# Slot weights at dispatch and eviction, and accumulating scatters into the residual rows

**Profiler page.** How to read it: one execution, slowest core, us unless ns; L and a number is a source line. 1 busy time by engine, 2 the same in 40 slices (tenths; PEclk the granted TensorE clock), 3 DMA queues, 4 the chain that set the end, 5 groups by cost and what they waited for, 6 DMA issues and landing times.

```text
span 684.5 us, 9034 instructions
## 1 busy us (share of the span) xinstructions
PE 633.3 (93%) x3367; PEld 522.9 (76%) x3368; DVE 373.9 (55%) x601; ACT 204.2 (30%) x324; POOL 186.4 (27%) x226
## 2 busy tenths in 40 slices
PE   3799999989999978899999999999999999996945
PEld 2688778868999856788888888888888888885831
DVE  7999477679654468623323422422423423365967
ACT  2466645537333415610111111111111111103241
POOL 5633674136554344120020020020020020025212
PEclk9999999899999998999999999999999999998987
DMA  6031252627474656202001001001010010220006
GB/s 216 33 123 71 89 186 78 230 69 271 143 258 129 256 197 235 92 1 62 0 4 59 1 9 52 0 17 44 0 28 33 0 48 14 70 87 28 16 2 123
DMA packets 28830, 57.75 MB, mean 84 GB/s; under 512 B 3348, under 2 KB 8230, under 8 KB 28664
## 3 DMA queue, kind: packets, MB, share of 16 engines
q1 hardware_dynamic: 24456, 43.86, 18.7%
q0 software_dynamic: 4336, 13.37, 6.4%
HBM read 39.66 MB, written 17.56 MB: 84 GB/s over the span
## 4 chain that ended last, share of the span: by engine, by line
PE 78%; DVE 8%; DMA 4%; issue 4%; ACT 3%; POOL 2%; SPq 0%; DVEq 0%; POOLq 0%; ACTq 0%
PE bank L1453 73%; PE bank L1467 2%; DMA wc_raw<-wc_in 1%; PE bank L1704 1%; DMA bias<-bias_in 1%; DVE oh_rows L969 1%; PE bank L1505 1%; DVE qtmp_x L1373 1%; DVE oh_cols L969 1%; DMA mixed<-y_dram 1%; PE bank L1733 1%; DVE xq L1378 1%; DVE stats L925 1%; ACT xh L720 1%; ACT wc_hi L708 1%
## 5 line engine op out<-in xcount | busy, mean ns | idle before, releaser
L1453 PE MATMUL bank<-c_hi,AT 128*128 128x512 f32 x448 | 176.0, 393 | 0.0
L1453 PE MATMUL bank<-c_lo,AT 128*128 128x512 f32 x448 | 175.5, 392 | 0.0
L708 ACT ACTIVATE c_hi<-b,degs 128x512 fp32r<-128x512 f32 x56 | 40.5, 724 | 259.5 <-DVE b L1290 259.2
L1290 DVE SCALAR_TENSOR_TENSOR b<-bank,degs,b 128x512 f32<-128x512 f32 x56 | 42.0, 750 | 120.9 <-PE bank L1453 116.9
L1453 PE MATMUL bank<-wc_hi,xT_hi 128*128 128x512 f32 x256 | 101.3, 396 | 2.2 <-DVE xT_lo L931 2.0
L1453 PE MATMUL bank<-wc_lo,xT_hi 128*128 128x512 f32 x256 | 100.5, 393 | 0.0
L1453 PE MATMUL bank<-wc_hi,xT_lo 128*128 128x512 f32 x256 | 100.4, 392 | 0.0
L1453 PEld LDWEIGHTS bank<-c_hi,AT 128*128 128x128 f32 x448 | 85.0, 190 | 17.6
L1453 PEld LDWEIGHTS bank<-c_lo,AT 128*128 128x128 f32 x448 | 84.8, 189 | 17.6
L611 POOL TENSOR_TENSOR wc_lo<-wc_raw,wc_hi 128x2048 fp32r<-128x2048 f32 x6 | 27.6, 4606 | 251.2 <-ACT wc_hi L708 251.2
L1285 DVE TENSOR_TENSOR b<-bank,b 128x512 f32<-128x512 f32 x56 | 38.6, 689 | 89.1 <-PE bank L1453 89.0
(11 more groups left out here) (251 smaller groups left out, 1036.5 us busy)
## 6 DMA issues: line engine op xcount, KB each, us to landing
exp_raw<-w_in SPq DMA_DIRECT2D x16, 512.0 KB, 5.9
wc_raw<-wc_in SPq DMA_DIRECT2D x8, 1024.0 KB, 5.4
at_dram<-at_stage SPq DMA_DIRECT2D x16, 256.0 KB, 2.2
AT<-at_dram SPq DMA_DIRECT2D x8, 512.0 KB, 5.8
mixed<-y_dram SPq DMA_DIRECT2D x16, 256.0 KB, 5.5
x<-x_in SPq DMA_DIRECT2D x8, 256.0 KB, 6.9
x_dram<-xrows SPq DMA_DIRECT2D x8, 256.0 KB, 2.0
x_spill<-x SPq DMA_DIRECT2D x8, 256.0 KB, 4.0
```

What stands on the lines that cost most here:

```text
L708: nc.scalar.activation(out_ap, in_ap, ACT.Copy, scale=scale).then_inc(done, 1)
L1290: return nc.vector.scalar_tensor_tensor(bs[i][:, m, :], bank[4 + m % banks][:, :], degs[:, factor, m:m + 1], bs[i][:, m, :], ALU.mult, ALU ...
L1453: return nc.tensor.matmul(out_ap, lhsT, rhs, start=start, stop=stop)
```

**Starting point.**

| | us |
|---|---|
| time, median of 3 runs | 687.25 (683.76 to 689.24) |
| profiled execution, own time | 686.26 |
| span of the profile | 684.5 |
| PE busy | 633.3 (93%) |
| DVE busy | 373.9 (55%) |
| ACT busy | 204.2 (30%) |
| POOL busy | 186.4 (27%) |
| first gather by slots issued, last scatter issued | 147.4, 243.8 |
| first product of the next layer | 260.1 |

**Reference program.**

```python
def _L0_ffn_ref(x, Wg, bg, W1, b1, W2, b2, Ws1, bs1, Ws2, bs2):
    S, B, D, F, E, K = (1024, 2, 512, 256, 8, 2)
    gate_logits = jnp.einsum('sbd,de->sbe', x, Wg) + bg
    weights, selected = jax.lax.top_k(gate_logits, K)
    weights = jax.nn.softmax(weights.astype(jnp.float32), axis=-1)
    onehot = jax.nn.one_hot(selected, E, dtype=weights.dtype)
    comb = jnp.einsum('sbk,sbke->sbe', weights, onehot)
    h = jax.nn.relu(jnp.einsum('sbd,edf->sbef', x, W1) + b1)
    y = jnp.einsum('sbef,efd->sbed', h, W2) + b2
    out = jnp.einsum('sbe,sbed->sbd', comb, y)
    hs = jax.nn.relu(jnp.einsum('sbd,df->sbf', x, Ws1) + bs1)
    shared = jnp.einsum('sbf,fd->sbd', hs, Ws2) + bs2
    out = out + 1.0 / K * shared
    return out
...
x = x + _L0_gnn_ref(_layernorm(x, axis=-1), edge_index, L0_gnn_weight, L0_gnn_bias)
x = x + _L0_ffn_ref(_layernorm(x, axis=-1)[None], ...)[0]
x = x + _L1_gnn_ref(_layernorm(x, axis=-1), edge_index, L1_gnn_weight, L1_gnn_bias)
x = x + _L1_ffn_ref(_layernorm(x, axis=-1)[None], L1_ffn_weight)[0]
```

**Patch.** The weight of each slot is now found with the slots: the two softmax weights are computed before the ranks are read, cut into three bf16 parts that sum to the fp32 value, spread over the blocks and carried to the slots by 16 further small matmuls. The eviction of a block multiplies by the slot's weight. `y_dram` has one row per row of `x`, and 128 spare rows for empty slots. Its rows are first filled with `x` (with the shared part for the first four row blocks); each scatter adds to them, and waits until the scatter before it has landed. At the end each row block is loaded once: the first four straight into `x`, the last four into `summed`, to which DVE adds half of the shared expert's output. Some loads and the split of the next layer's weights are placed elsewhere in their queues.

```diff
-        to_row = at("to_row", [P, BLKS], U32, 203)
-        from_row = at("from_row", [P, BLKS], U32, 203.125)
+        row = at("row", [P, BLKS], U32, 203)
+        slot_weight = at("slot_weight", [P, BLKS], F32, 203.125)
...
-        mixed = [at(f"mixed{c}", [P, NB, D], F32, U + 48 + 16 * c) for c in range(TOP)]
+        summed = at("summed", [P, NB, D], F32, U + 48)
...
-        y_dram = nc.dram_tensor("y_dram", [TOP * N + BLKS * P, D], F32, kind="Internal").ap()
+        x_dram = nc.dram_tensor("x_dram", [N + P, D], F32, kind="Internal").ap()
+        y_dram = nc.dram_tensor("y_dram", [N + P, D], F32, kind="Internal").ap()
...
+            sp.wait_ge(rows_stored, 16 * (NB + 1))
+            sp.wait_ge(gcn_kept, NB)
+            sp.dma_start(y_dram[N:N + P, :], x[:, NB - 1, :]).then_inc(sums_begun, 16)
+            for m in (*range(EARLY, NB), *range(EARLY)):
+                if m < EARLY:
+                    sp.wait_ge(x_summed, m + 1)
+                sp.dma_start(y_dram[m * P:(m + 1) * P, :], x[:, m, :]).then_inc(sums_begun, 16)
             sp.wait_ge(xb_turned, PARKED)
             sp.wait_ge(exp_hi_done, 4)
             load_expert(5)
+            sp.wait_ge(slots_done, 2)
             load_expert(7)
...
             for m in range(NB):
-                for c in range(TOP):
-                    sp.dma_start(mixed[c][:, m, :], y_dram[c * N + m * P:c * N + (m + 1) * P, :]).then_inc(x_ld[m], 16)
+                to = x if m < EARLY else summed
+                sp.dma_start(to[:, m, :], y_dram[m * P:(m + 1) * P, :]).then_inc(x_ld[m], 16)
...
             def scatter(b):
                 pool.wait_ge(yb_kept, b + 1)
-                nc.gpsimd.indirect_dma_start(y_dram, bass.IndirectOffsetOnAxis(to_row[:, b:b + 1], 0), yb[:, b % YS, :], None).then_inc(scattered[b % YS], 16)
+                if b:
+                    pool.wait_ge(scattered[(b - 1) % YS], 16 * ((b - 1) // YS + 1))
+                else:
+                    pool.wait_ge(sums_begun, 16 * (NB + 1))
+                nc.gpsimd.indirect_dma_start(y_dram, bass.IndirectOffsetOnAxis(row[:, b:b + 1], 0), yb[:, b % YS, :], None,
+                                             compute_op=ALU.add).then_inc(scattered[b % YS], 16)
...
             expert_hi(2)
+            act.wait_ge(topdiff, 1)
+            nc.scalar.activation(pair[:, 1, :], pair[:, 0, :], ACT.Exp).then_inc(topexp, 1)
             hidden(2)
             hidden(3)
-            act.wait_ge(topdiff, 1)
-            nc.scalar.activation(pair[:, 1, :], pair[:, 0, :], ACT.Exp).then_inc(topexp, 1)
...
-                if m == 4:
+                if m == 3:
                     cheb_hi(1, 1)
...
+            def shared_half(m):
+                dve.wait_ge(shared_done, m + 1)
+                dve.wait_ge(sums_begun, 16 * (NB + 1))
+                nc.vector.tensor_scalar(x[:, m, :], bank[SHARED_BANKS[m % EARLY]][:, :], 0.5, None, ALU.mult).then_inc(x_summed, 1)
...
+            dve.wait_ge(topexp, 1)
+            link(nc.vector.tensor_scalar(pair[:, 2, :], pair[:, 1, :], 1.0, None, ALU.add))
+            link(nc.vector.reciprocal(pair[:, 3, :], pair[:, 2, :]))
+            link(nc.vector.tensor_tensor(pair[:, 4, :], pair[:, 1, :], pair[:, 3, :], ALU.mult))
+            rest = pair[:, 3:5, :].rearrange("p c m -> p (c m)")
+            for n in range(3):
+                link(nc.vector.tensor_copy(weight_bits[:, :, n], rest))
+                if n < 2:
+                    link(nc.vector.tensor_tensor(weight_rest[:, n, :], rest, weight_bits[:, :, n], ALU.subtract))
+                    rest = weight_rest[:, n, :]
             dve.wait_ge(ranked, 1)
...
-            link(nc.vector.scalar_tensor_tensor(to_row[:, :], idf[:, 0, :], 1.0, idf[:, 1, :], ALU.subtract, ALU.add))
-            nc.vector.tensor_scalar(from_row[:, :], to_row[:, :], N - 1, None, ALU.bitwise_and).then_inc(ids_ready, 1)
+            nc.vector.scalar_tensor_tensor(row[:, :], idf[:, 0, :], 1.0, idf[:, 1, :], ALU.subtract, ALU.add).then_inc(slots_ready, 1)
...
+            nc.vector.tensor_tensor(in_blk_weight[:, :, :, :], in_blk[:, :, :].rearrange("p j (q b) -> p j q b", q=1).broadcast_to(by_bits),
+                                    weight_bits[:, :, :].rearrange("p j (q b) -> p j q b", b=1).broadcast_to(by_bits), ALU.mult).then_inc(onehots_ready, 1)
...
+            dve.wait_ge(slots_done, 2)
+            bits = bank[2][:, 2 * BLKS:5 * BLKS].rearrange("p (q b) -> p q b", q=3)
+            link(nc.vector.tensor_copy(slot_weight[:, :], bits[:, 2, :]))
+            link(nc.vector.tensor_tensor(slot_weight[:, :], bits[:, 1, :], slot_weight[:, :], ALU.add))
+            nc.vector.tensor_tensor(slot_weight[:, :], bits[:, 0, :], slot_weight[:, :], ALU.add).then_inc(slots_ready, 1)
...
-                nc.vector.tensor_copy(yb[:, b % YS, :], bank[1 + b % 2][:, :]).then_inc(yb_kept, 1)
+                if b == 0:
+                    dve.wait_ge(slots_ready, 2)
+                nc.vector.tensor_scalar(yb[:, b % YS, :], bank[1 + b % 2][:, :], slot_weight[:, b:b + 1], None, ALU.mult).then_inc(yb_kept, 1)
...
             for m in range(EARLY, NB):
-                shared_out(m)
+                shared_half(m)
...
                 if m < NB:
-                    dve.wait_ge(x_ld[m], 16 * (1 + TOP))
-                    dve.wait_ge(x_summed, m + 1)
-                    for c in range(TOP):
-                        last = nc.vector.scalar_tensor_tensor(x[:, m, :], mixed[c][:, m, :], pair[:, 3 + c, m:m + 1], x[:, m, :], ALU.mult, ALU.add)
-                        if c == 0:
-                            link(last)
-                    last.then_inc(x_summed, 1)
-                    dve.wait_ge(x_summed, NB + m + 1)
+                    dve.wait_ge(x_ld[m], 32)
+                    if m >= EARLY:
+                        dve.wait_ge(x_summed, m + 1)
+                        nc.vector.tensor_tensor(x[:, m, :], summed[:, m, :], x[:, m, :], ALU.add).then_inc(x_summed, 1)
+                        dve.wait_ge(x_summed, NB + m - EARLY + 1)
                     ln_stats(2, m, x[:, m, :])
...
-                if m in (NB - 2, NB - 1):
-                    cheb_lo(1, m - NB + 2)
+                if m in (NB, NB + 1):
+                    cheb_lo(1, m - NB)
...
+            pe.wait_ge(onehots_ready, 2)
+            for j in range(CHUNKS):
+                last = mm(bank[2][:, 2 * BLKS:5 * BLKS], oh_slot[:, j // 2, :, j % 2], in_blk_weight[:, j, :, :].rearrange("p q b -> p (q b)"),
+                          j == 0, j == CHUNKS - 1)
+            last.then_inc(slots_done, 1)
```

More of the change, by code:

```diff
@@ L264, in build @@
         moved = at("moved", [1, BLKS], F32, T + 11.25)
+        weight_bits = at("weight_bits", [P, CHUNKS, 3], BF16, T + 11.375)
+        weight_rest = at("weight_rest", [P, 2, CHUNKS], F32, T + 11.5)
+        in_blk_weight = at("in_blk_weight", [P, CHUNKS, 3, BLKS], BF16, T + 11.625)
         wc_hi = [at(f"wc_hi{i}", [P, KD, D], F32R, U + (0, 96)[i]) for i in range(2)]
@@ L290, in build @@
         at_dram = nc.dram_tensor("at_dram", [P, NB, N], F32, kind="Internal").ap()
-        x_dram = nc.dram_tensor("x_dram", [N, D], F32, kind="Internal").ap()
-        y_dram = nc.dram_tensor("y_dram", [TOP * N + BLKS * P, D], F32, kind="Internal").ap()
+        x_dram = nc.dram_tensor("x_dram", [N + P, D], F32, kind="Internal").ap()
+        y_dram = nc.dram_tensor("y_dram", [N + P, D], F32, kind="Internal").ap()
         edges_in = sem("edges_in")
@@ L341, in build @@
         rows_stored = sem("rows_stored")
+        sums_begun = sem("sums_begun")
         gates_done = sem("gates_done")
@@ L345, in build @@
         onehots_ready = sem("onehots_ready")
-        ids_done = sem("ids_done")
-        ids_ready = sem("ids_ready")
+        slots_done = sem("slots_done")
+        slots_ready = sem("slots_ready")
         places_ready = sem("places_ready")
@@ L480, in store_rows @@
                 sp.dma_start(x_dram[m * P:(m + 1) * P, :], normed(1, m)).then_inc(rows_stored, 16)
-            for m in range(NB - 1):
+            store_rows(0)
+            sp.dma_start(x_dram[N:N + P, :], normed(1, 0)).then_inc(rows_stored, 16)
+            for m in range(1, NB - 1):
                 store_rows(m)
@@ L489, in _ @@
             load_expert(6)
-            sp.wait_ge(rows_stored, 16 * NB)
+            sp.wait_ge(rows_stored, 16 * (NB + 1))
[5 more added lines that the diff above has]
+                sp.dma_start(y_dram[m * P:(m + 1) * P, :], x[:, m, :]).then_inc(sums_begun, 16)
             sp.wait_ge(xb_turned, PARKED)
@@ L517, in _ @@
             for m in range(NB):
-                sp.wait_ge(x_summed, NB + m + 1)
+                if m < EARLY:
+                    sp.wait_ge(x_ld[m], 32)
+                else:
+                    sp.wait_ge(x_summed, NB + m - EARLY + 1)
                 sp.dma_start(x_spill[:, m, :], x[:, m, :]).then_inc(spilled, 16)
@@ L579, in _ @@
             iota(number[:, :], [[0, 1]], 1, 1, consts)
```

(30 more changed lines are left out.)

**Estimate beforehand.** The prediction took TensorE to bound the kernel almost everywhere, the expert stage included. It summed 687.3 + 15 (scatter chain) + 4 (loads) + 1 (dispatch) - 5 (collecting) = 702 us, range 685 to 716.

**After the run.** Slower: a run takes 7.1% more time than it did.

The changed kernel took 734.28 us (median of 4 runs, 733.29 to 738.09) against 687.31 us for the kernel before (4 runs, 683.76 to 689.24). The ratio is 1.0712, with a 95% interval from 1.0678 to 1.0745: slower by 7%. The profiled execution took 733.63 us, its span is 731.9 us, against 684.5 us before.

A forecast was written before the change was run, and what follows sets the result against it.

The forecast's parts named there:

- its one large term: Expert stage: waiting adding scatters make a block take 4.5 us against 3.81, times 22 blocks, +15 us.
- The beat: Expert stage, time per block: 4.2 us for the scatter plus 0.3 us to the next issue, 4.5 us against 3.81.
- The landing of an adding scatter: Expert stage: taken as 4.2 us, from adding stores of the same 256 KB at the kernel's end.
- The restart: Expert stage: 0.3 us from one scatter's landing to the next scatter's issue.
- The loads beside the chain: Expert stage: loads of the experts and of AT slow some scatters and count fully in a chain, +4 us.
- 19 had been said: Expert stage, interval of the scatters: +15 us for the 22 blocks and +4 us for the loads.
- Dispatch: Before the expert stage: eight small linked operations, most fitting into VectorE's 3.18 us wait for the ranks, +1 us.
- Collecting: After the scatters: eight loads for sixteen, the 1.54 us pair gone for four row blocks, halved for four; -5 us.
- the two pairs: Collecting: two 1.54 us pairs of operations were said to stand before the first product.
- at most 1.54: Products after collecting: little idle time to give back, at most the 1.54 us seen ahead of one.
- The chance of 0.10 for faster: Expert stage: adding scatter lands within 3.5 us, beat stays 3.81, only savings remain, 682 to 684 us; chance 0.10.

**Why the prediction was wrong.**

The prediction said 702 us, 685 to 716, and the kernel took 734.28. The direction and the mechanism were right: adding scatters that wait for each other are slower than TensorE's blocks and pull the expert stage to their own pace. The sum was wrong by its one large term, the time of a block in this chain: it was put 15 us over 22 blocks above TensorE's pace, and with what slow landings added the interval grew by 52.1 us.

**The main cause.** A block can leave no faster than one scatter lands and the next is issued. In the changed kernel that is 4.9 us of landing and about 0.75 us of restart, 5.66 us at the median, against the 3.81 us that TensorE needs for a block. The interval from the first scatter's issue to the last one's grew from 79.95 to 132.08 us. It takes both properties together. With the wait but plain scatters the kernel took 693.6 us (landing 2.74 us, beat 3.5 us, just under 3.81). With additions spread over three tables, so that three may be in flight, it took 691.3 us (landing 5.3 us, beat 3.81 us). With three tables and plain scatters, so neither property, it took 681.3 us, and with both 734.3 us. With additions to two tables, two in flight, it took 687.7 us.

**The beat was said to be 4.5 us, and it is 5.66.** This is the step that failed. It has two parts.

- The landing of an adding scatter was put at 4.2 us, near the best case of the adding stores at the kernel's end (4.1 to 5.4, 4.5 at the median), without a reason for taking the best case. Measured were 4.6 us at the least and 4.9 at the median. Those stores are direct and keep POOL 0.89 us at the median; an adding scatter keeps it 1.59 us. With these 0.70 us more of issue, 4.2 would have become 4.9, an estimate. Compared with the plain scatter, whose landing in a chain is 2.74 us, the addition brings 2.2 us; its issue is 0.6 us longer (1.59 against 0.99), and what makes the other 1.6 us no run shows.
- The restart was put at 0.3 us, which is POOL's gap between two instructions that wait for nothing. From a landing to the next issue it takes about 0.75 us, with plain scatters as with adding ones.

Over 22 blocks 1.16 us too little is 26 us. A further 4 us lie in what it was compared with: the 22 intervals of the kernel before took 79.95 us, 3.63 us each, not 3.81, because one scatter followed 1.29 us behind another there, once the gathers had ended (213.17 and 214.46 us), and the last one 3.13 us behind.

**The loads beside the chain were put at 4 us.** The two landings beside the loads of the next layer's matrix AT took 8.8 and 8.2 us, which is 7.2 us above two usual ones. Right in kind and put at about half the size. The three shortfalls, 26, 4 and 3 us, are the 33 us by which the interval of the scatters was missed (52 us more than before, where 19 had been said). The last landing, which no block hides, brings 2.2 us more.

**Dispatch was put at +1 us.** The three softmax operations and the five that cut the weights fit wholly into the time in which DVE waits for the ranks; the first gather by slots was issued at 147.40 us instead of 147.41. The first block's output came later, though: the first scatter is issued 2.4 us later than before. On its way are, on DVE, the 1.29 us that spread the weights over the blocks and the three small operations that read them, together about 1.8 us; that these are the cause was not tested. In the kernel with neither wait nor addition the interval from the first scatter to the last was 1.7 us longer as well, with no cause shown.

**Collecting was put at -5 us.** Between the last landing and the next layer's first product 4.9 us were saved: the first rows are back 2.8 us after the last landing instead of 6.4, and the pair of operations of 1.5 us that stood in the chain is gone. Of the two pairs that the prediction counted before that product, one was in the chain. Behind that product another 4.5 us were saved, where the prediction had granted at most 1.54. TensorE ran through the eight products with no idle time above 0.25 us, where it had stood 1.54 us in one place and 0.45 in another before. The first product took 4.5 us instead of 5.2, at a granted clock of 0.81 (312 to 320 us) instead of 0.70 (260 to 268 us), for which the prediction had no term. The other 1.8 us were not taken apart. In all 9.4 us were saved where 5 had been said, which by luck made the error of the sum 4 us smaller. With neither wait nor addition the whole rest of the change is worth 4.6 us: 9.3 us of savings behind the last scatter's issue, less 4.5 us ahead of it, in the profiled runs.

**The chance of 0.10 for faster** rested on an adding scatter that lands within 3.5 us. None landed under 4.6.

The Trainium skill, "DMA: Bandwidth & Descriptors", section "Rules for kernel authors", says that an accumulating transfer reads its destination and writes it later, and that the earlier transfer's semaphore has to be waited for. By that rule the wait cannot simply be dropped while all scatters share one table; no run here tried it. On the same page of the Trainium skill, the section "Anatomy of one DMA — SWDGE (gpsimd) path" has a fixed part of about 2.0 us and a rest by bytes, which makes 2.6 us for 256 KB, an estimate; the plain scatter's 2.74 us agrees, and the adding scatter's 4.9 us lies 2.3 us above it.

**What to carry to other kernels.**

Before a transfer is made to wait for the one before it, add its landing and the restart of the issuing engine, and hold the sum against the beat of the stage: what was hidden latency with several in flight becomes the pace with one. Take both from rows of the same form (indirect, adding, behind a wait), and count every slow landing in full. Where an order is needed because transfers touch the same rows, a second destination in turn gives the pace back, and here already two in flight were enough. Its price was not measured: the kernel with two tables leaves out filling and collecting the second one, and even so its 687.7 us do not beat the kernel before (685.9 us beside it).

**What the runs showed of the hardware that had not been expected.**

- An adding scatter of 256 KB lands 4.9 us after its issue at the median, a plain one in the same chain 2.74 us. GpSimd spends 1.59 us instead of 0.99 us on its issue, and the queue counts 64 packets more for each.
- From a landing to the issue that waited for it, 0.7 to 0.8 us pass on GpSimd, for plain scatters as for adding ones.
- Adding scatters that do not wait for the one before still cost 10.0 us (691.27 us against 681.28 with plain ones). The software queue's share of the DMA engines' time rises from 6.4% to 10.5%, and a load of 1 MB beside them took 13.2 us instead of 9.3. Some 3 us of the cost came with the clock, an estimate: behind the 4.52 us for which TensorE stood idle at this load, the granted clock was 0.51 for 6.5 us.
